# An expert tile pass with its four TensorE pieces two steps apart, and ScalarE's Silu for the gate

### What does this kernel compute?

```python
def _silu_mul(gu, inter):
    return jax.nn.silu(gu[:, :inter]) * gu[:, inter:]

topk_w, topk_idx = jax.lax.top_k(routing_probs, K)      # K = 4 of 16 experts
combine = (jax.nn.one_hot(topk_idx, E) * topk_w[..., None]).sum(1)
def step(acc, ew):
    w_gu, w_d, cw = ew
    h = _silu_mul(x @ w_gu.T, I)                         # I = 176
    return (acc + h @ w_d.T * cw[:, None], None)
sparse, _ = jax.lax.scan(step, acc0, (expert_gate_up, expert_down, combine.T))
return (shared + sparse).reshape(orig_shape)
```

### What does the change do?

Gate-up now runs two steps behind the turn of x, the turn of the inner tile four, and down six (before: one, two, three), and ScalarE and VectorE follow. The turned operands get four buffers in place of two, and the inner tile three. ScalarE computes the gate with Silu in place of Tanh, and the VectorE operation that made silu from tanh goes. The expert number of tile s-1 is read in step s. The combines start three steps later, counted in steps.

```diff
@@ -37,6 +37,7 @@
 NX = 8
 NG = 3
 NY = 8
+NP = 4
 
 
 UNIT = 1024
@@ -239,9 +240,9 @@
         products_mem = [kv_part[n][:].rearrange("p g c n -> p (g c n)").bitcast(F32) for kv_part in kvh for n in range(2)]
         xg = [t_hi[:, n * E:(n + 1) * E] for n in range(4)] + products_mem
         bxT = [[t_hi[:, 1024 + 256 * n + 128 * h:1152 + 256 * n + 128 * h].bitcast(F16)
-                .rearrange("p (c n) -> p c n", c=KC) for n in range(2)] for h in range(2)]
-        bhT = [[t_hi[:, 1536 + 256 * n + 128 * h:1664 + 256 * n + 128 * h].bitcast(F16)
-                .rearrange("p (c n) -> p c n", c=2) for n in range(2)] for h in range(2)]
+                .rearrange("p (c n) -> p c n", c=KC) for n in range(NP)] for h in range(2)]
+        rows_mem = [t[:].bitcast(F16) for t in (*x_sb, x1[0])]
+        bhT = [[rows_mem[n][:, E * h:E * (h + 1)].rearrange("p (c n) -> p c n", c=2) for n in range(NP)] for h in range(2)]
         z_mem = z[:].rearrange("p c g j i -> p (c g j i)")
         yg = [[t_lo[:, (TOP * n + j) * E:(TOP * n + j + 1) * E] for j in range(TOP)] for n in range(2)]
         yg += [[z_mem[:, j * E:(j + 1) * E] for j in range(TOP)]]
@@ -250,7 +251,7 @@
         acc = [st[:, 1024 + n * E:1024 + (n + 1) * E] for n in range(2)] + [z_mem[:, TOP * E:(TOP + 1) * E]]
         bth = [st[:, 1536 + n * INTER:1536 + (n + 1) * INTER] for n in range(2)]
         bga = [st[:, 1888 + n * INTER:1888 + (n + 1) * INTER] for n in range(2)]
-        bhh = [st[:, 2240 + n * E:2240 + (n + 1) * E] for n in range(2)]
+        bhh = [st[:, 2240 + n * E:2240 + (n + 1) * E] for n in range(3)]
 
         psum = [stack.enter_context(nc.psum_tensor(f"ps{n}", [P, 512], F32)) for n in range(8)]
 
...
@@ -770,7 +771,7 @@
                 e = experts[t]
                 for kc in range(KC):
                     for a, b, first, end in products(kc == 0, kc == KC - 1):
-                        last = nc.tensor.matmul(psum[2 + t % 2][:, 0:2 * INTER], bxT[a][t % 2][:, kc, :],
+                        last = nc.tensor.matmul(psum[2 + t % 2][:, 0:2 * INTER], bxT[a][t % NP][:, kc, :],
                                                 egu[b][:, bass.ds(e, 1), kc, :].rearrange("p a n -> p (a n)"),
                                                 start=first, stop=end)
                 last.then_inc(t_gu.sem, 1)
@@ -780,7 +781,7 @@
                     emptied(4 + t)
                 t_inner.wait(pe, t)
                 t_hlo.wait(pe, t - 2)
-                to, h = psum[4 + t % 2], bhh[t % 2]
+                to, h = psum[4 + t % 2], bhh[t % 3]
                 for c in range(2):
                     last = nc.tensor.transpose(to[:, c * P:(c + 1) * P], h[:, c * P:(c + 1) * P], id_sb[:])
                 last.then_inc(t_hT.sem, 1)
@@ -793,19 +794,19 @@
                 e = experts.pop(t)
                 to = psum[6 + t % 2][:, 0:E]
                 for a, b, first, _ in products(True, False):
-                    nc.tensor.matmul(to, bhT[a][t % 2][:, 0, :], eda[b][:, bass.ds(e, 1), :].rearrange("p a n -> p (a n)"),
+                    nc.tensor.matmul(to, bhT[a][t % NP][:, 0, :], eda[b][:, bass.ds(e, 1), :].rearrange("p a n -> p (a n)"),
                                      start=first, stop=False)
-                nc.tensor.matmul(to, bhT[0][t % 2][:, 1, :], edb[:, bass.ds(e, 1), :].rearrange("p a n -> p (a n)"),
+                nc.tensor.matmul(to, bhT[0][t % NP][:, 1, :], edb[:, bass.ds(e, 1), :].rearrange("p a n -> p (a n)"),
                                  start=False, stop=False)
-                nc.tensor.matmul(to, bhT[1][t % 2][:, 1, :], edb[:, bass.ds(e, 1), :].rearrange("p a n -> p (a n)"),
+                nc.tensor.matmul(to, bhT[1][t % NP][:, 1, :], edb[:, bass.ds(e, 1), :].rearrange("p a n -> p (a n)"),
                                  start=False, stop=True).then_inc(t_dn.sem, 1)
 
-            for s in range(TILES + 3):
-                for piece, behind in ((turn_x, 0), (gate_up, 1), (turn_inner, 2), (down_tile, 3)):
+            for s in range(TILES + 6):
+                for piece, behind in ((turn_x, 0), (gate_up, 2), (turn_inner, 4), (down_tile, 6)):
                     if 0 <= s - behind < TILES:
                         piece(s - behind)
-                    if piece is gate_up and s < TILES:
-                        experts[s] = pe.value_load(table[0:1, s:s + 1], min_val=0, max_val=EXPERTS - 1)
+                    if piece is gate_up and 0 <= s - 1 < TILES:
+                        experts[s - 1] = pe.value_load(table[0:1, s - 1:s], min_val=0, max_val=EXPERTS - 1)
 
 
         @block.scalar
@@ -990,20 +991,20 @@
 
             def x_hi(t):
                 t_xT.wait(act, t)
-                t_gu.wait(act, t - 2)
-                nc.scalar.activation(bxT[0][t % 2].rearrange("p c n -> p (c n)"), psum[t % 2][:, 0:E], ACT.Copy)\
+                t_gu.wait(act, t - NP)
+                nc.scalar.activation(bxT[0][t % NP].rearrange("p c n -> p (c n)"), psum[t % 2][:, 0:E], ACT.Copy)\
                     .then_inc(t_xhi.sem, 1)
 
             def gate_th(t):
                 t_gu.wait(act, t)
-                t_ga.wait(act, t - 2)
-                nc.scalar.activation(bth[t % 2], psum[2 + t % 2][:, 0:INTER], ACT.Tanh, scale=0.5 / WS)\
+                t_inner.wait(act, t - 2)
+                nc.scalar.activation(bth[t % 2], psum[2 + t % 2][:, 0:INTER], ACT.Silu, scale=1.0 / WS)\
                     .then_inc(t_th.sem, 1)
 
             def inner_hi_tile(t):
                 t_hT.wait(act, t)
-                t_dn.wait(act, t - 2)
-                nc.scalar.activation(bhT[0][t % 2].rearrange("p c n -> p (c n)"), psum[4 + t % 2][:, 0:E], ACT.Copy)\
+                t_dn.wait(act, t - NP)
+                nc.scalar.activation(bhT[0][t % NP].rearrange("p c n -> p (c n)"), psum[4 + t % 2][:, 0:E], ACT.Copy)\
                     .then_inc(t_hhi.sem, 1)
 
             def y_out(t):
@@ -1014,8 +1015,8 @@
                 t_y.wait(act, t)
                 act.dma_start(ybuf[t * P:(t + 1) * P, :], y_sb[t % NY]).then_inc(s_ys[t % NY], 16)
 
-            for s in range(TILES + 3):
-                for piece, behind in ((x_hi, 0), (gate_th, 1), (inner_hi_tile, 2), (y_out, 3)):
+            for s in range(TILES + 6):
+                for piece, behind in ((x_hi, 0), (gate_th, 2), (inner_hi_tile, 4), (y_out, 6)):
                     if 0 <= s - behind < TILES:
                         piece(s - behind)
 
@@ -1376,36 +1377,32 @@
                     if s - behind == NB - 1 and name in table_after:
                         table_after[name]()
 
-            for n in range(2):
+            for n in range(3):
                 nc.vector.memset(bhh[n][:, P:], 0.0).then_inc(s_set, 1)
-            dve.wait_ge(s_set, 14)
+            dve.wait_ge(s_set, 15)
             cw4_done.wait(dve, NB - 1)
 
 
             def x_lo(t):
                 t_xhi.wait(dve, t)
-                t_gu.wait(dve, t - 2)
-                nc.vector.tensor_tensor(bxT[1][t % 2].rearrange("p c n -> p (c n)"), psum[t % 2][:, 0:E],
-                                        bxT[0][t % 2].rearrange("p c n -> p (c n)"), ALU.subtract).then_inc(t_xlo.sem, 1)
+                t_gu.wait(dve, t - NP)
+                nc.vector.tensor_tensor(bxT[1][t % NP].rearrange("p c n -> p (c n)"), psum[t % 2][:, 0:E],
+                                        bxT[0][t % NP].rearrange("p c n -> p (c n)"), ALU.subtract).then_inc(t_xlo.sem, 1)
 
             def gate_tile(t):
                 t_th.wait(dve, t)
-                nc.vector.scalar_tensor_tensor(out=bga[t % 2], in0=bth[t % 2], scalar=1.0,
-                                               in1=psum[2 + t % 2][:, 0:INTER], op0=ALU.add, op1=ALU.mult)\
-                    .then_inc(t_ga.sem, 1)
-                t_ga.wait(dve, t)
-                t_hT.wait(dve, t - 2)
+                t_hT.wait(dve, t - 3)
                 up = psum[2 + t % 2][:, INTER:2 * INTER]
-                nc.vector.scalar_tensor_tensor(out=bhh[t % 2][:, 0:INTER], in0=up, scalar=SILU, in1=bga[t % 2],
+                nc.vector.scalar_tensor_tensor(out=bhh[t % 3][:, 0:INTER], in0=up, scalar=1.0 / WS, in1=bth[t % 2],
                                                op0=ALU.mult, op1=ALU.mult)
-                nc.vector.scalar_tensor_tensor(out=bhh[t % 2][:, P + 64:INTER + 64], in0=up[:, P:INTER], scalar=SILU,
-                                               in1=bga[t % 2][:, P:INTER], op0=ALU.mult, op1=ALU.mult)                    .then_inc(t_inner.sem, 1)
+                nc.vector.scalar_tensor_tensor(out=bhh[t % 3][:, P + 64:INTER + 64], in0=up[:, P:INTER], scalar=1.0 / WS,
+                                               in1=bth[t % 2][:, P:INTER], op0=ALU.mult, op1=ALU.mult)                    .then_inc(t_inner.sem, 1)
 
             def inner_lo_tile(t):
                 t_hhi.wait(dve, t)
-                t_dn.wait(dve, t - 2)
-                nc.vector.tensor_tensor(bhT[1][t % 2].rearrange("p c n -> p (c n)"), psum[4 + t % 2][:, 0:E],
```

(14 more changed lines are left out.)

### What did one profiled run look like?

One profiled execution on the slowest core, in us unless ns is written; L12 is line 12 of the kernel. 1 busy time (PEld: TensorE's weight loads), 2 busy tenths in 40 slices (PEclk: granted clock), 3 DMA queues, 4 the chain that ended last, 5 costly groups with the idle time before them and its releaser, 6 DMA issues.

```text
span 620.4 us, 18614 instructions
## 1 busy us (share of the span) xinstructions
PE 583.3 (94%) x5901; PEld 458.1 (74%) x5901; DVE 491.8 (79%) x1516; ACT 416.3 (67%) x1060; POOL 397.1 (64%) x439
## 2 busy tenths in 40 slices
PE   7898899999999999999999999978899999999990
PEld 3458679888888898888888988966577777677760
DVE  4648788989978889899878768677577799899892
ACT  3777977878868778778677585532366666666660
POOL 1237767879878878878788878696100255545554
PEclk9999999999999999999999999999999999999995
DMA  6935333244333142342302011002444577778753
GB/s 175 305 107 169 93 106 122 77 129 132 102 124 108 61 137 86 105 145 91 103 33 96 24 65 53 19 35 90 149 130 137 166 217 227 224 230 232 210 169 109
DMA packets 55680, 78.93 MB, mean 127 GB/s; under 512 B 7330, under 2 KB 46370, under 8 KB 55588
## 3 DMA queue, kind: packets, MB, share of 16 engines
q1 hardware_dynamic: 37300, 48.51, 26.0%
q0 software_dynamic: 6912, 18.88, 10.2%
q10 hardware_dynamic: 11376, 10.36, 4.8%
HBM read 44.43 MB, written 33.29 MB: 125 GB/s over the span
## 4 chain that ended last, share of the span: by engine, by line
PE 79%; POOL 7%; issue 6%; ACT 2%; DVE 2%; DMA 2%; SPq 1%; POOLq 0%; DVEq 0%; ACTq 0%
PE ps L773 11%; PE ps L655 9%; PE ps L552 7%; PE ps L585 6%; PE ps L486 5%; PE ps L677 5%; PE ps L785 4%; PE ps L796 4%; PE ps L540 4%; PE ps L605 4%; PE ps L589 3%; PE ps L762 3%; POOL kv_lo L1479 2%; PE ps L523 2%; PE ps L513 2%
## 5 line engine op out<-in xcount | busy, mean ns | idle before, releaser
L1479 POOL TENSOR_TENSOR kv_lo<-kv,kv_hi 128x512 f16<-128x512 f32 x64 | 80.3, 1256 | 30.6 <-ACT kv_hi L911 30.3
L1549 POOL DMA_INDIRECT toeplitz_lo<-y_slots,slots x44 | 43.0, 978 | 82.2 <-DMA y_slots<-stage 59.8
L773 PE MATMUL ps<-w_gate_up_hi,toeplitz_hi 128*128 x316 | 83.6, 313 | 0.0
L1518 POOL DMA_INDIRECT x_slots<-x_norm,slots x64 | 69.0, 1079 | 18.9 <-issue 14.6
L1467 POOL TENSOR_TENSOR kv<-ctx_t_sb,v_t 128x512 f32<-128x512 f32 x64 | 69.0, 1088 | 15.9 <-ACT v_t L900 15.8
L880 ACT ACTIVATE probs<-ps,row_neg_max 128x128 f32<-128x128 f32 x256 | 71.8, 393 | 0.5 <-DVE row_neg_max L1085 0.3
L552 PEld LDWEIGHTS ps<-v_ones,probs_t 128*128 128x128 f32 x512 | 62.2, 192 | 2.2
L552 PE MATMUL ps<-v_ones,probs_t 128*128 128x17 f32 x512 | 60.7, 256 | 0.0
L585 PE MATMUL ps<-kv_hi,toeplitz_hi 128*128 128x128 f16 x256 | 56.3, 220 | 3.3 <-POOL kv_lo L1479 1.7
L994 ACT ACTIVATE toeplitz_hi<-ps 128x256 f16<-128x256 f32 x79 | 30.4, 384 | 42.3 <-ACT stage L1013 17.4
L585 PE MATMUL ps<-kv_hi,toeplitz_lo 128*128 128x128 f16 x256 | 56.0, 219 | 0.0
(11 more groups left out here) (226 smaller groups left out, 2074.6 us busy)
## 6 DMA issues: line engine op xcount, KB each, us to landing
stage<-in_w_units SPq DMA_DIRECT2D x36, 512.0 KB, 3.8
x_slots<-zeros SPq DMA_DIRECT2D x15, 512.0 KB, 4.6
toeplitz_hi<-x_slots SPq DMA_DIRECT2D x40, 128.0 KB, 2.9
y_slots<-stage ACTq DMA_DIRECT2D x40, 128.0 KB, 3.2
y_slots<-kv ACTq DMA_DIRECT2D x39, 128.0 KB, 2.8
kv_hi<-x_slots SPq DMA_DIRECT2D x20, 128.0 KB
x_slots<-zeros SPq DMA_DIRECT2D x1, 2432.0 KB, 11.8
kv_lo<-x_slots SPq DMA_DIRECT2D x19, 128.0 KB, 3.3
```

What stands on the lines that cost most here:

```text
L773: last = nc.tensor.matmul(psum[2 + t % 2][:, 0:2 * INTER], bxT[a][t % 2][:, kc, :], egu[b][:, bass.ds(e, 1), kc, :].rearrange("p a n -> p ...
L1479: nc.gpsimd.tensor_tensor(flat(kvh[1][g % 2]), kv[g % 2][:].rearrange("p h j i -> p (h j i)"), flat(kvh[0][g % 2]), ALU.subtract).then_inc ...
L1518: pool.indirect_dma_start(out=xbuf, out_offset=bass.IndirectOffsetOnAxis(ap=slots[:, row, j:j + 1], axis=0), in_=xn[2][row % 2][:], in_off ...
L1549: pool.indirect_dma_start(out=yg[n][j], out_offset=None, in_=ybuf[0:(last_tile(row) + 1) * P], in_offset=bass.IndirectOffsetOnAxis(ap=slot ...
```

### What were the times without the change?

| | |
|---|---|
| median of 3 | 624.76 us (623.7 to 624.77) |
| the profiled execution's own time | 622.28 us |
| its span | 620.4 us |
| granted clock over the span | 0.989 |
| tile pass: first turn of x to the last down matmul | 440.84 to 604.6 us |
| busy, share of the span | PE 94%, PEld 74%, DVE 79%, ACT 67%, POOL 64% |

### Faster or slower?

About level: a run takes 0.46% more time than it did.

| | before | after |
|---|---|---|
| median of 20 runs | 624.41 us (622.58 to 625.68) | 626.95 us (625.32 to 631.19) |
| the profiled execution's own time | 622.28 us | 629.13 us |
| its span, granted clock | 620.4 us, 0.989 | 627.2 us, 0.984 |
| VectorE busy | 491.8 us | 467.5 us |

The ratio is 1.0046, 95% interval 1.0031 to 1.0061: the change makes the kernel 2.9 us slower by the ratio, 2.5 by the medians. The two profiled executions lie 6.8 us apart, one faster and one slower than its median, so that the traces are compared here stretch by stretch.

What follows compares the result with a forecast made beforehand. TensorE was taken to set the pace at 2.0 us a tile. Steady state 0, end about +2.3 and fill -0.4 us summed to +1.9 us, giving 626.6 us, between 624.6 and 628.8 us.

Steps and rivals of the forecast that it cites:

- +1.9 us: Whole kernel: the predicted net slowdown, from about 2.3 us later at the end and 0.4 us gained in the fill.
- Steady state, no gain: Middle of the tile pass: TensorE does not wait for the removed VectorE operation and keeps its fifteen matmuls, so 0 us.
- The 0.09 us gap between gate-up and the turn of the inner tile: TensorE in each tile step: 0.24 us against 0.15 us without a number read; the difference is its register read and stays.
- The rival, 620 us: Tile pass: gap and small waits are VectorE's handover, returning some 7 us; chance of faster by over 0.2%: 0.14.
- The end, +2.3 us: End of tile pass: one turn, two gate-ups and one inner turn precede down 74, delaying its store about 2.3 us.
- The fill, -0.4 us: First steps of the tile pass: waits shrink with more independent work, less a possible table-load stall; net 0.4 us gained.
- 1.4 us of waits: First steps of the tile pass: waits other than the 0.79 us load wait, some 1.4 us, shrink with more independent work.
- about 1 us for a table load: ScalarE in the first steps: Silu may load another table, stalling the second or third step for about 1 us.

### Why was the prediction right, and what it missed?

**The main cause.** The change costs 2.9 us (ratio 1.0046), by two things of like size. The wider spacing sends out the results that the tail waits for 2.4 us later: the spacing alone took 625.56 us against 624.01, a ratio of 1.0016 whose interval (0.9997 to 1.0035) just holds 1. And Silu brings a slower first part of the kernel, in which no Silu is computed: Silu alone took 625.84 us against 624.01, with a tile pass as long as before. The forecast of 626.6 us met a measured 626.95 us, but it had only the first of the two in its sum, as +1.9 us. That the number came so near is in part luck: the start cost about 1 us that it did not have, the fill lost 0.7 us where it expected to gain 0.4, and of the later store not all reached the end.

**Steady state, no gain: right.** The prediction held that TensorE sets the pace at 2.0 us a tile and that VectorE's operation is off the path. VectorE's busy time fell from 18.22 to 14.93 us in a window of 20, and a tile took 2.03 us before and after. With Silu alone, which removes the same operation, the 70 tiles from the ninth turn of x to the last took 142.21 us against 142.07.

**The 0.09 us gap between gate-up and the turn of the inner tile, TensorE's register read and not a handover from VectorE: the traces agree.** With VectorE's operation gone and the distance doubled, the starts of the last gate-up matmul and of the turn lie 0.24 us apart as before, in the median of some 60 steps that read a number, and 0.15 us where none is read. The read itself was not taken out, so this is an inference. The rival, 620 us, did not come.

**The end, +2.3 us: right, and the largest single term.** With the pieces two steps apart, TensorE does one more turn, two gate-ups and an inner turn before the down matmuls of tile 74, and row 14's gathers wait for the store of that tile. The store went from 0.61 to 6.24 us behind the turn of the last tile, 78, which itself comes one gate-up, two inner turns and three downs sooner; by their medians (0.99, 0.25 and 0.55 us) that is 3.1 us of work. So the end order delays the store by 5.63 less 3.1, 2.5 us. The forecast took 0.9 us for a gate-up and left out the 0.09 us of its register read. With the pieces drawn together again in the last tiles, all else left, the store went back to 0.62 us, the stretch from the first turn of x to this store shortened by 3.06 us (161.23 to 158.17), and the kernel took 625.41 us in place of 626.95.

Not all of the delay reaches the end. The store released row 14's first gather after 2.64 us where it had taken 3.64 before; this varies from 2.6 to 3.7 us between the traces, and no run separates why. And the end has a second path that nearly ties: row 15's gathers need the store of tile 78. In the kernel before with one Silu and with one Tanh added, the first of row 15's gathers waited 2.12 and 1.63 us for that store, and from row 14's first gather to the end it was 19.7 and 19.2 us in place of 18. The spacing hardly moves this store: it goes out 164.25 us after the first turn of x before, 164.18 with the spacing alone and 165.15 with the whole change. The prediction, and the lines it went by, had the first path alone.

**The fill, -0.4 us: wrong, the term that was mis-sized.** It was the sum of 1.4 us of waits that more independent work would fill and about 1 us for a table load. With the pieces two steps apart the same 3.1 us of work are gone from ahead of the ninth turn of x. It came 2.9 us sooner with the spacing alone (12.27 us after the first, against 15.16) and 2.4 us sooner with the whole change (12.75). So the spacing by itself lost 0.2 us in the fill, and the 1.4 us did not come. One reason stands in the timelines: the turns now come faster than the tiles of x land. The third turn waited 0.85 us for its tile with the whole change, 0.98 with the spacing alone. The table load lasts 1.28 us, right before the first Silu; the Trainium skill, in "ScalarE: Activation LUTs", section "What ACT_TABLE_LOAD costs", gives 1283 ns for it, and the trace agrees. The section adds 1380 ns for a drain; here the load begins 0.02 us after the end of the operation before it and no such time shows. What it cost is 0.5 us at most, and that is not shown to be its own: with the table loaded ahead of the pass the ninth turn came after 12.74 us all the same, since the third tile's x landed later (a wait of 1.43 us), and with Silu alone, the load in the fill, it came after 15.15 us against 15.16. Together the fill is a loss of some 0.7 us and not a gain of 0.4.

**What the prediction did not have: Silu slows the start.** It treated all before the tile pass as unchanged, as the instructions are. But in the five kernels with a Silu, VectorE waited 6.7 to 7.2 us for the first group of loads, in the three without 5.3 to 5.7, and the second row started 1.0 to 2.0 us later. A single Silu of 128x1, added to the kernel before, brings this; the same operation as Tanh does not. In time, the ratio with one Silu, 1.0017 (626.20 us), has an interval that holds 1, and with one Tanh it is 0.9996 (624.61 us). Much of that scatter goes with the granted clock that each execution lists, about 0.62 us for 0.001 of it. At equal clock, by this estimate, one Silu costs 1.2 us (0.7 to 1.8), one Tanh 0.0 us (-0.5 to 0.6), and Silu as the gate 0.9 us (0.4 to 1.4), all with the pieces one step apart: as much as the later start, to within the noise. A part of the 1.0036 of Silu alone is that its executions had a lower clock (0.9851 in the mean, against 0.9864 for the kernel before beside it).

**The clock in the first part.** In four of the five traces with Silu, one or two windows of 10 us in the first 90 had a mean granted clock of 0.83 or 0.84. A row that holds one from 30 us on is 1.4 to 1.7 us longer (19.45 against 17.94 us from the third to the fourth row's statistics, whole change against before). But the kernel with one Tanh has such a window as well, from 390 to 400 us, and one of the five with Silu has none. That Silu, or its later loads, lowers the clock is therefore not shown. In the profiled execution of the whole change its two windows cost 0.6 and 1.5 us, a part of why that execution is 6.8 us behind the one before where the medians are 2.5 apart.

**What stays open.** Why the loads at the start land later in a program that has Silu. A second function table to be made ready is a guess that no run tested. And the shares do not add up to the tenth: 1.0 to 1.6 us for the spacing alone and 0.9 (at equal clock) to 2.2 us for Silu alone against 2.5 to 2.9 us for both, each with about 1 us of uncertainty.

### What carries over to other kernels?

Distance between the stages of a software pipeline pays only where a stage waits for the one before it; where the pacing engine has no such waits, it only moves late results back, and a tail that hangs on them (here gathers, combines and a store of 18 us) moves with them. Count the work that the new order puts ahead of each result that the tail waits for; here there were two, and only one of them moved by much. And price a function that is new to the program over the whole program, its start and its clock included, with a control that has one small operation of it, and another with the same operation in an old function. Compare times at equal clock where the clock is on record, and look at the control's clock before a low one is put down to the change.

### What did the runs show of the hardware that was not expected?

- One ScalarE operation with a function that needs a second table (Silu beside Exp, Tanh and Copy) moved the landing of the first group of loads by 1.0 to 1.9 us in every trace, over 400 us ahead of its use. At equal granted clock it cost 1.2 us, and the same operation as Tanh 0.0 us.
- A stretch at the lower clock (a window of 10 us with a mean of 0.83 or 0.84) came at different places of the same first part, at 10, 30, 60 or 390 us, or not at all, with Silu and without. Those from 30 and 60 us lengthened their row by 1.4 to 1.7 us, the one from 10 us by 0.6.
- A table load on ScalarE that comes between operations took 1.28 us and no visible time more. With the pieces one step apart the ninth turn of x came no later for it (15.15 us against 15.16), two steps apart by 0.5 us at most.
- The gap in which TensorE reads a number into a register is not constant: in steps that read one, the last gate-up matmul and the next turn started 0.20 to 0.63 us apart. Its mean over some 60 steps was 0.25 us in the trace with the quickest seventy tiles (141.56 us) and 0.28 in the slowest (143.04).
